# Feed-forward stages of a macaron layer: who clears, who rectifies and how PSUM is turned on the way out

## The chip, the core and the metric

One core of a Trainium2 chip. The metric is the device time of one execution, in microseconds (us), of this core; the median of the runs counts. The engines are named as in the profile: PE is TensorE (matmul), PEld its weight load, DVE is VectorE, ACT is ScalarE, POOL is GpSimd, SP is SyncE (here it issues the DMAs).

## What is computed

One macaron layer over x of 1 x 2048 x 128 in f32: a half-weighted feed-forward, attention, and the same feed-forward again, each behind a layer norm:

```python
x = x + 0.5 * ffn(layernorm(x))
x = x + attn(layernorm(x))          # 16 heads of 64, causal, RoPE, latent K and V
x = x + 0.5 * ffn(layernorm(x))
...
# ffn: groups of 32 tokens; in each group every one of 32 x 4 experts picks one token
logits = einsum('bgtd,des->bgtes', grouped, controller) + tie
perm = (logits == max(logits, over t))
dispatched = einsum('bgtd,bgtes->bgesd', grouped, perm)
inner = relu(einsum('bgesd,desf->bgesf', dispatched, f1) + bias)
intermediate = einsum('bgesf,esfd->bgesd', inner, f2)
out = einsum('bgesd,bgtes->bgtd', intermediate, perm)
```

## The kernel before

Each engine has a program of its own, written out by hand in order; engines wait for one another through semaphores. Tokens lie in 16 tiles of 128, four tiles to a chunk, four chunks. The feed-forward runs twice (`ffn(0)`, `ffn(1)`), with eight head pairs of attention between them.

**Opening of the first feed-forward.** SP loads x in four chunks. POOL writes the identity and mask tiles and then clears `blocks`, 128 x 2048 per chunk in four memsets (L482). ACT copies the half identity and half mask (L1032, L1033), which only attention uses. DVE takes statistics per chunk (bn_stats L1188, bn_aggr L1191, the add of eps L1193), ACT takes the square root (L982, with a table load), DVE the reciprocal (L1199) and the normalised `xn` (L1202). PE turns `xn` (L613), ACT copies it out (L986), PE makes the logits (L620), DVE adds the tie, takes the maximum and compares (L1210, L1214, L1216: `choose`). Between, PE turns attention's weights (L579 to L590), which ACT copies out (L952, `copy_turned_weights`).

**Dispatch.** Per chunk PE turns the choice (L630). Its four 32-row bands go into the diagonal of `blocks`: three by ACT (L998), one by DVE (L1225). PE multiplies a tile of `xn`, in a high and a low part, with its `blocks` (L658, L660) into one of four banks of PSUM. The result, 128 x (4 x 128), is copied into `dispT`, even tiles by ACT (L1005), odd tiles by DVE (L1232). The copy reads PSUM in a row and writes SBUF one element per 256 bytes. Before every later chunk ACT also rounds the high part of `xn` (L991), and POOL takes the low part (L488).

**Rectifying.** PE makes `inner` in four quarters q of 64 matmuls each, in four banks (L689). DVE adds the bias (L1268). `hidden` lies in the memory of `dispT`. In it, 32 of 128 rows of each quarter-set hold values and the rest must be zero, so that one matmul can serve four expert sets: POOL clears a quarter once its matmuls are done (L495, `zero_hidden`), then ACT rectifies sets 0 and 1 (L1044), DVE sets 2 and 3 (L1276), 32 rows each. In the first feed-forward PE also has matmuls of attention's value weights here (L598, `value_weights(1)`), and ACT copies these out between its second and third quarter.

**Second product and combining.** For j in 0..15 PE makes two matmuls (L707) into bank j % 4; even j are copied out by ACT (L1054), odd j by DVE (L1281), into `interT`. These copies too write one element per 512 bytes. PE waits for the copy of j - 4 before it writes the bank again. Then PE turns `interT` (L732), ACT and DVE copy `inter` (L1058, L1302), PE combines (L722), DVE adds to x (L1286).

**Attention and its last unit.** Each head pair has four units (query blocks) of 4, 8, 12 and 16 steps. A step: PE scores (L860, L862), ACT exp (L1128), POOL sums rows (L555), PE values (L843). In the last unit of the last pair a table `EARLY` fits the opening of the second feed-forward between the steps: DVE clears `blocks` (L1403); `ln` at step 1 (chunks 0 and 1) and at step 10 (chunk 2) is statistics on DVE, `roots` on ACT (a table load, the square root, then exp's table again), and `normalize` on DVE; `turn`, `logits`, `choose`, `flip` follow at later steps. Chunk 3 is done behind attention.

Of the kernel before, what the change touches and what calls it, by code (L numbers as in the profile page):

```python
# [20 lines left out]
F32 = mybir.dt.float32  # L21
# [234 lines left out]
def macaron_kernel(nc, x_in, wq, w_kv_down, w_k_up, w_v_up, wo, controller, f1, bias, f2,  # L256
                   rope_cos, rope_sin, tie, out):
    persistent, ffn_memory, attn_memory = ExitStack(), ExitStack(), ExitStack()
    with persistent:
# [12 lines left out]
        rstd = sb("rstd", [P, NT])  # L272
        ident = sb("ident", [P, P])
# [5 lines left out]
        zero_col = sb("zero_col", [P, 1])  # L279
        tie_sb = sb("tie_sb", [P, GT])  # L280
# [70 lines left out]
        def sem(name):  # L351
# [8 lines left out]
        pool_const, halves_ready, zeroed, blocks_zeroed, hidden_zeroed, masked = map(  # L360
            sem, ["pool_const", "halves_ready", "zeroed", "blocks_zeroed", "hidden_zeroed", "masked"])
        wprep_mm, wprep_out = sem("wprep_mm"), sem("wprep_out")
# [3 lines left out]
        xn_hi_ready, xn_lo_ready = sem("xn_hi_ready"), sem("xn_lo_ready")  # L366
# [100 lines left out]
        def _(pool):  # L467
# [13 lines left out]
            for c in range(NC):  # L481
                nc.gpsimd.memset(blocks[:, TPC * c:TPC * c + TPC, :, :].bitcast(F32), 0.0).then_inc(blocks_zeroed, 1)  # L482
# [16 lines left out]
            zero_hidden(0)  # L499
# [65 lines left out]
            zero_hidden(1)  # L565
# [3 lines left out]
        def _(pe):  # L569
# [107 lines left out]
            def ffn(f):  # L677
# [272 lines left out]
        def _(act):  # L950
# [32 lines left out]

            def copy_xT(k, c):
# [8 lines left out]
            def copy_choice(f, c):  # L993
                act.wait_ge(perm_mm, NC * f + c + 1)
                act.wait_ge(blocks_zeroed, NC * f + c + 1)
                for r in range(3):
# [5 lines left out]
            def copy_dispatched(f, tiles):  # L1002
                for i in tiles:
                    act.wait_ge(disp_mm, NT * f + i + 1)
                    nc.scalar.copy(dispT[:, :, 4 * i:4 * i + 4].rearrange("p e r -> p r e"),  # L1005
                                   psum[:, dispatch_bank(f, i), :].rearrange("p (r e) -> p r e", r=QUADS)
                                   ).then_inc(disp_act, 1)

            def first_choice():
                for c in range(NC):  # L1010
                    roots(0, c)
                for c in range(NC):
                    copy_xT(0, c)
                    if c < 2:
                        high_parts_xn(0, c)
                copy_turned_weights()
# [10 lines left out]
            act.wait_ge(pool_const, 8)  # L1027
# [446 lines left out]
```

## Time and profile before

| | |
|---|---|
| median of 3 runs | 1139.93 us (1139.89 to 1142.7) |
| the profiled execution, its own time | 1140.09 us |
| its span, first to last instruction | 1138.4 us |
| mean granted TensorE clock | 0.941 of full speed |
| PE busy | 1025.8 us (90%) |
| DVE busy | 767.6 us (67%) |
| POOL busy | 704.9 us (62%) |
| ACT busy | 606.6 us (53%) |

1.7 us of the profiled execution lie around its span. Times in the rows are from the span's start. In a row of the timeline stand the start, the length, the engine, the line of the kernel, the operation, output and inputs with their shapes, the number of instructions merged, and in brackets the idle time of the engine just before with what ended it. A view of groups by line has the busy time and the mean duration in ns instead, and then the idle time.

### The profile page before, as it was taken

The page shows a single profiled execution, that of the slowest core. Times are in us where ns is not written, and L with a number is a line of the kernel's source. Part 1 is how long each engine was busy: PE and PEld are TensorE (multiplying, and loading weights), DVE is VectorE, ACT ScalarE, POOL GpSimd, SP SyncE. Part 2 cuts the span into 40 slices and gives each one's busy share as a digit, 9 for nine tenths or more (in the row PEclk, how much of TensorE's full clock was granted, in tenths as well). Part 3 has the DMA queues.
Part 4 walks back from the last instruction along what each step waited for, and adds up shares of the span by engine and source line. Part 5 has one row for each costly group of instructions (what it writes and reads, how often), then busy time and mean ns, then how long its engine had stood idle before and what let it go on. Part 6 is the DMA issues. An engine that isn't in the chain of part 4 may idle for free.

```text
span 1138.4 us, 19086 instructions
## 1 busy us (share of the span) xinstructions
PE 1025.8 (90%) x6334; PEld 612.0 (54%) x6334; DVE 767.6 (67%) x1251; ACT 606.6 (53%) x1163; POOL 704.9 (62%) x593
## 2 busy tenths in 40 slices
PE   4696689999999999999999999999999999997768
PEld 3575455545554555455545564655455646553447
DVE  8668677666766676667666756676757665755475
ACT  4755344754475447553654466446654664435544
POOL 3303246786677567857784778467847785775720
PEclk9995589999999999999999999899999999998989
DMA  8023320242024202420141015110602050200301
GB/s 244 2 75 80 86 56 1 56 111 56 2 56 111 55 0 56 111 55 0 44 122 40 15 28 138 27 28 3 157 8 54 0 144 23 56 1 1 126 24 38
DMA packets 40143, 65.23 MB, mean 57 GB/s; under 512 B 6721, under 2 KB 12065, under 8 KB 39841
## 3 DMA queue, kind: packets, MB, share of 16 engines
q1 hardware_dynamic: 40096, 64.64, 22.4%
q8 instruction: 26, 0.43, 0.2%
q14 instruction: 21, 0.16, 0.0%
HBM read 13.24 MB, written 1.05 MB: 13 GB/s over the span
## 4 chain that ended last, share of the span: by engine, by line
PE 71%; DVE 14%; ACT 5%; issue 4%; SPq 3%; DMA 3%; POOL 0%; DVEq 0%; ACTq 0%
PE psum L843 19%; PE psum L860 14%; PE psum L862 9%; PE psum L781 9%; DVE row_max L1355 4%; PE psum L824 4%; PE psum L811 3%; PE psum L707 3%; PE psum L768 3%; DMA k_sides<-parts 2%; ACT psum L1102 2%; SPq L435 1%; SPq L440 1%; DVE xn L1202 1%; ACT probs L1128 1%
## 5 line engine op out<-in xcount | busy, mean ns | idle before, releaser
L555 POOL TENSOR_TENSOR rowacc<-probs,rowacc 128x1024 f32<-128x1024 f32 (+3 forms) x264 | 521.7, 1976 | 81.9 <-ACT probs L1128 63.0
L1128 ACT ACTIVATE probs<-psum 128x512 f32<-128x512 f32 (+3 forms) x640 | 309.0, 531 | 372.3 <-PE psum L862 369.9
L1355 DVE TENSOR_REDUCE row_max<-psum 128x2 f32<-128x1024 f32 (+3 forms) x320 | 329.7, 1061 | 136.7 <-PE psum L781 82.5
L860 PE MATMUL psum<-q_sides,k_sides 128*128 128x512 f32 (+3 forms) x640 | 269.2, 425 | 15.7 <-ACT probs L1128 15.1
L843 PE MATMUL psum<-probs,latent 128*64 128x512 f32 (+3 forms) x1280 | 278.8, 558 | 0.0
L862 PE MATMUL psum<-q_sides,k_sides 128*128 128x512 f32 (+3 forms) x640 | 237.7, 375 | 0.0
L860 PEld LDWEIGHTS psum<-q_sides,k_sides 128*128 128x128 f32 x640 | 123.1, 192 | 115.8 <-ACT probs L1128 49.6
L781 PE MATMUL psum<-k_sides,q_sides 64*128 64x512 f32 (+3 forms) x640 | 143.7, 463 | 34.5 <-DVE row_max L1355 14.4
L555 POOL TENSOR_TENSOR rowacc<-probs 128x1024 f32<-128x1024 f32 x24 | 57.2, 2384 | 157.2 <-ACT probs L1128 157.2
L1102 ACT COPY psum<-psum 32x512 f32<-32x512 f32 x256 | 141.4, 552 | 15.3 <-PE psum L768 7.3
L843 PEld LDWEIGHTS psum<-probs,latent 128*64 128x64 f32 x1280 | 79.0, 138 | 119.5 <-issue 86.0
L781 PEld LDWEIGHTS psum<-k_sides,q_sides 64*128 64x128 f32 x640 | 61.7, 190 | 138.1 <-issue 107.9
L862 PEld LDWEIGHTS psum<-q_sides,k_sides 128*128 128x128 f32 x640 | 124.7, 195 | 11.5 <-issue 1.0
L1337 DVE TENSOR_TENSOR rope_a<-psum,cos_sb 128x512 f32<-128x512 f32 x64 | 45.2, 706 | 97.2 <-ACT psum L1102 95.4
L538 POOL TENSOR_SCALAR_AFFINE_SELECT probs<-probs 128x128 f32<-128x128 f32 x256 | 69.7, 298 | 65.3 <-ACT probs L1128 65.3
L1383 DVE SCALAR_TENSOR_TENSOR x_sb<-psum,rinv,x_sb 128x128 f32<-128x128 f32 x256 | 72.0, 344 | 38.2 <-PE psum L811 36.7
L824 PEld LDWEIGHTS psum<-ones_col,rowacc 128*128 128x128 f32 x512 | 60.9, 192 | 3.8 <-POOL rowacc L555 2.2
L824 PE MATMUL psum<-ones_col,rowacc 128*128 128x1 f32 x512 | 60.2, 247 | 0.0
L1110 ACT ACTIVATE q_sides<-psum 1x512 fp32r<-1x512 f32 x64 | 37.6, 588 | 34.5 <-PE psum L797 33.2
L1342 DVE TENSOR_TENSOR psum<-psum,rope_a 128x512 f32<-128x512 f32 x64 | 44.8, 700 | 7.0 <-DVE psum L1339 0.5
L1346 DVE CAST parts<-psum 128x512 fp32r<-128x512 f32 x64 | 44.2, 691 | 3.4
L811 PEld LDWEIGHTS psum<-w_out,o_sb 64*128 64x128 f32 x512 | 38.8, 227 | 13.5 <-issue 12.4
(110 smaller groups left out, 933.0 us busy)
## 6 DMA issues: line engine op xcount, KB each, us to landing
q_sides<-parts SPq DMA_DIRECT2D x64, 256.0 KB, 3.5
k_sides<-parts SPq DMA_DIRECT2D x64, 256.0 KB, 3.7
q_sides<-parts SPq DMA_DIRECT2D x64, 128.0 KB, 3.6
k_sides<-parts SPq DMA_DIRECT2D x64, 128.0 KB, 2.9
f_sb<-in_L_ffn_f_dram SPq DMA_DIRECT2D x2, 2048.0 KB, 9.1
x_sb<-in_L_attn_x_dram SPq DMA_DIRECT2D x4, 256.0 KB, 3.4
cos_sb<-in_rope_cos_dram SPq DMA_DIRECT2D x4, 256.0 KB, 4.9
sin_sb<-in_rope_sin_dram SPq DMA_DIRECT2D x4, 256.0 KB, 6.8
```

What stands on the lines that cost most here:

```text
L538: kept = nc.gpsimd.affine_select(out=slot[:, h, q0:q0 + P], in_=slot[:, h, q0:q0 + P], compare_op=ALU.is_ge, fill=0.0, base=0, pattern=[[1 ...
L555: nc.gpsimd.tensor_tensor(acc, slot[:, :, q0:512], before, ALU.add).then_inc(acc_done, 1)
L781: last = nc.tensor.matmul(psum[:, bank + 1 - h, 0:n], q_split[rows, h, q0:q0 + P], k_twice[rows, h, 512 * c:512 * c + n], start=True, stop ...
L811: last = nc.tensor.matmul(psum[:, bank + h, P * tt:P * tt + P], o_sb[rows, (b + 1) % 2, P * tt:P * tt + P], w_out[rows, :], start=True, st ...
L824: last = nc.tensor.matmul(psum[:, 7, TPC * h + tt:TPC * h + tt + 1], rowacc[:, b % 2, h, P * tt:P * tt + P], ones_col[:, :], start=True, s ...
L843: last = nc.tensor.matmul(psum[64 * h:64 * h + 64, 6, q0:512], latent[:, i, :], probs[:, (UNIT_START[b] + i) % 4, h, q0:512], start=i == 0 ...
L860: nc.tensor.matmul(psum[:, h, q0:512], k_twice[:, h, keys], q_split[:, h, cols], start=True, stop=False)
L862: done = nc.tensor.matmul(psum[:, h, q0:512], k_ones[:, h, keys], q_shift[:, h, cols], start=False, stop=True)
L1102: nc.scalar.copy(psum[to:to + 32, bank + 1, :], psum[of:of + 32, bank, :]).then_inc(turned_ready, 1)
L1128: nc.scalar.activation(probs[:, (UNIT_START[b] + i) % 4, h, q0:512], psum[:, h, q0:512], ACT.Exp, scale=DH ** -0.5).then_inc(exp_done, 1)
L1355: nc.vector.reduce_max(row_max[:, :, tt, blk % 2, c:c + 1], psum[:, 2 + 2 * turn:4 + 2 * turn, 0:n], AX_X).then_inc(duo_free[turn], 1)
L1383: added = nc.vector.scalar_tensor_tensor(out=tok, in0=psum[:, 2 + 2 * turn + h, P * tt:P * tt + P], scalar=rinv[:, TPC * h + tt:TPC * h + ...
```

## The change

Six things are done, all outside the loop over the head pairs:

1. POOL clears nothing of `blocks` and `hidden` any more. For the first feed-forward ACT clears chunks 0 and 1 of `blocks` by copies of a zero column (128 x 2048 each), DVE chunks 2 and 3 by memsets ahead of its statistics. ACT's copies of the half identity and half mask go behind the fourth `copy_xT`, ahead of the turned weights.
2. The relus write all 128 rows: each has a per-row factor, a column of `own_rows` that is 1 in the set's own 32 rows and 0 in the others, as ACT's scale and as DVE's multiplier. DVE makes `own_rows` first of all (five small memsets).
3. Of the four bands of `blocks`, ACT casts two, DVE two.
4. The copies into `dispT` and `interT` are turned: they write SBUF in order of address (runs of 4 and of 8 elements) and read PSUM with a stride (128 and 64 elements).
5. In the last unit `xn` of chunks 0 to 2 is made by ACT, as identity with scale `rstd` and bias `minus_mean`; DVE makes `minus_mean` (128 x 4) after the reciprocal.
6. In the first feed-forward ACT copies the value weights out behind quarter 0 and rounds `w_hi` behind quarter 3; PE waits for the former ahead of j = 2, not of j = 0.

```diff
-            for c in range(NC):
-                nc.gpsimd.memset(blocks[:, TPC * c:TPC * c + TPC, :, :].bitcast(F32), 0.0).then_inc(blocks_zeroed, 1)
...
-            def zero_hidden(f):
-
-                for q in range(4):
-                    pool.wait_ge(inner_mm, 4 * f + q + 1)
-                    nc.gpsimd.memset(hidden[:, 4 * q:4 * q + 4, :, :], 0.0).then_inc(hidden_zeroed, 1)
...
             def choice_copied(f, c):
-                pe.wait_ge(perm_act, 3 * (NC * f + c + 1))
-                pe.wait_ge(perm_dve, NC * f + c + 1)
+                pe.wait_ge(perm_act, 2 * (NC * f + c + 1))
+                pe.wait_ge(perm_dve, 2 * (NC * f + c + 1))
...
                     value_weights(1)
-                    pe.wait_ge(wprep_out, 14)
 
                 for j in range(NE // 2):
+                    if f == 0 and j == 2:
+                        pe.wait_ge(wprep_out, 14)
...
+            def normalize(c):
+
+                act.wait_ge(minus_mean_ready, c + 1)
+                for i in range(TPC * c, TPC * c + TPC):
+                    nc.scalar.activation(xn[:, i, :], x_sb[:, i, :], ACT.Identity, bias=minus_mean[:, i:i + 1],
+                                         scale=rstd[:, i:i + 1]).then_inc(xn_ready, 1)
...
-                    nc.scalar.copy(dispT[:, :, 4 * i:4 * i + 4].rearrange("p e r -> p r e"),
-                                   psum[:, dispatch_bank(f, i), :].rearrange("p (r e) -> p r e", r=QUADS)
+                    nc.scalar.copy(dispT[:, :, 4 * i:4 * i + 4],
+                                   psum[:, dispatch_bank(f, i), :].rearrange("p (r e) -> p e r", r=QUADS)
                                    ).then_inc(disp_act, 1)
...
+            act.wait_ge(pool_const, 6)
+            for c in range(2):
+                nc.scalar.copy(blocks[:, TPC * c:TPC * c + TPC, :, :].rearrange("p t r e -> p (t r e)"),
+                               zero_col[:, :].broadcast_to([P, TPC * QUADS * P])).then_inc(blocks_zeroed, 1)
...
                     for s in range(2):
-                        rows = slice(NF * s, NF * s + NF)
-                        nc.scalar.activation(hidden[rows, 4 * q:4 * q + 4, s, :],
-                                             inner[rows, 8 * q:8 * q + 8, :].rearrange("p (j e) g -> p j (e g)", e=2),
-                                             ACT.Relu).then_inc(inner_act, 1)
-                    if f == 0 and q == 1:
+                        nc.scalar.activation(hidden[:, 4 * q:4 * q + 4, s, :],
+                                             inner[:, 8 * q:8 * q + 8, :].rearrange("p (j e) g -> p j (e g)", e=2),
+                                             ACT.Relu, scale=own_rows[:, s:s + 1]).then_inc(inner_act, 1)
+                    if f == 0 and q == 0:
                         copy_value_weights(1)
-
+                    if f == 0 and q == 3:
                         act.wait_ge(wprep_out, 10)
                         nc.scalar.copy(w_hi[:, :, :], wall[:, :, 0, :]).then_inc(w_hi_ready, 1)
...
+                if k == 2 and c < 3:
+                    nc.vector.scalar_tensor_tensor(out=minus_mean[:, tiles], in0=meanvar[:, tiles, 0], scalar=-1.0,
+                                                   in1=rstd[:, tiles], op0=ALU.mult, op1=ALU.mult
+                                                   ).then_inc(minus_mean_ready, 1)
+                    return
...
             def first_choice():
+                for c in range(2, NC):
+                    nc.vector.memset(blocks[:, TPC * c:TPC * c + TPC, :, :].bitcast(F32), 0.0).then_inc(blocks_zeroed, 1)
...
-                        nc.vector.tensor_scalar_max(hidden[rows, 4 * q:4 * q + 4, s, :],
-                                                    inner[rows, 8 * q:8 * q + 8, :].rearrange(
-                                                        "p (j e) g -> p j (e g)", e=2), 0.0).then_inc(inner_dve, 1)
+                        nc.vector.tensor_scalar(hidden[:, 4 * q:4 * q + 4, s, :],
+                                                inner[:, 8 * q:8 * q + 8, :].rearrange("p (j e) g -> p j (e g)", e=2),
+                                                own_rows[:, s:s + 1], 0.0, ALU.mult, ALU.max).then_inc(inner_dve, 1)
```

DVE's copies into `dispT` and both engines' copies into `interT` are turned in the same way as the one shown.

## Rows read from the trace of the kernel before

**Rows 1.** The page's chain that ended last, shares of the span by engine.

```profile
PE 71%; DVE 14%; ACT 5%; issue 4%; SPq 3%; DMA 3%; POOL 0%; DVEq 0%; ACTq 0%
```

**Rows 2.** The timeline of the opening, DVE and POOL.

```profile
3.69 0.87 DVE L1188 BATCH_NORM_STATS2 stats<-x_sb 128x6 f32<-128x128 f32 x4 [3.69 <-DMA x_sb<-in_L_attn_x_dram]
...
4.87 4.77 DVE L1193 TENSOR_SCALAR var_eps<-meanvar 128x4 f32<-128x4 f32 x1
...
9.70 0.38 DVE L1191 BATCH_NORM_AGGREGATE meanvar<-stats 128x2 f32<-128x6 f32 x4
...
2.31 7.04 POOL L482 MEMSET blocks<- 128x2048 f32 x4
```

**Rows 3.** The timeline of the last unit, a DVE memset beside POOL's work.

```profile
1032.32 1.76 DVE L1403 MEMSET blocks<- 128x2048 f32 x1 [0.37 <-issue]
...
1029.63 4.87 POOL L555 TENSOR_TENSOR rowacc<-probs,rowacc 128x1024 f32<-128x1024 f32 x2 [7.40 <-ACT probs L1128]
```

**Rows 4.** Groups by line and shape, 0 to 135 us: busy, mean ns, idle before.

```profile
L1232 DVE COPY dispT<-psum 128x512 f32<-128x512 f32 x8 | 7.8, 1046 | 4.7 <-PE psum L660 4.7
L1005 ACT COPY dispT<-psum 128x512 f32<-128x512 f32 x8 | 7.7, 1057 | 0.1
...
L1302 DVE COPY dispT<-psum 128x512 f32<-128x512 f32 x8 | 5.4, 688 | 2.7 <-PE psum L732 2.7
...
L1058 ACT COPY dispT<-psum 128x512 f32<-128x512 f32 x8 | 4.7, 586 | 6.0 <-PE psum L732 6.0
...
L1032 ACT COPY half_ident<-ident_bf 64x128 bf16<-64x128 bf16 x4 | 1.2, 296 | 0.4 <-POOL causal_bf L478 0.3
```

**Rows 5.** The timeline of the first dispatch: PE at two chunk starts, ACT ahead.

```profile
36.02 0.47 PE L658 MATMUL psum<-blocks,xn_hi 128*128 128x512 f32 x1 [1.51 <-ACT dispT L1005]
...
40.04 0.47 PE L658 MATMUL psum<-blocks,xn_hi 128*128 128x512 f32 x1 [1.92 <-ACT dispT L1005]
...
23.87 1.07 ACT L952 COPY wall<-psum 128x512 f32<-128x512 f32 x2 [1.73 <-PE psum L579]
```

**Rows 6.** The timeline of PE, first feed-forward, around the relus.

```profile
45.48 3.42 PE L689 MATMUL psum<-dispT,f_sb 128*32 128x64 f32 x226
...
50.49 1.58 PE L598 MATMUL psum<-interT 64*64 64x128 f32 x16
55.82 15.76 PE L707 MATMUL psum<-dispT,f_sb 128*128 128x256 f32 x64 [3.75 <-ACT wv_wo L952]
```

**Rows 7.** The timeline of the second feed-forward around the relus: PE, DVE, POOL.

```profile
1095.86 3.00 PE L689 MATMUL psum<-dispT,f_sb 128*32 128x64 f32 x200 [1.19 <-DVE dispT L1232]
...
1104.97 16.95 PE L707 MATMUL psum<-dispT,f_sb 128*128 128x256 f32 x64 [4.16 <-DVE dispT L1276]
...
1098.96 5.86 DVE L1276 TENSOR_SCALAR dispT<-logits 32x512 f32<-32x512 f32 x2 [1.19 <-POOL dispT L495]
...
1108.83 0.87 DVE L1276 TENSOR_SCALAR dispT<-logits 32x512 f32<-32x512 f32 x2
...
1097.04 7.05 POOL L495 MEMSET dispT<- 128x2048 f32 x4 [7.79 <-PE psum L689]
```

**Rows 8.** The timeline of the last unit around the two layer norms.

```profile
1027.17 1.28 ACT L1128 ACT_TABLE_LOAD   x1
...
1027.40 1.11 DVE L1202 TENSOR_SCALAR xn<-x_sb,meanvar,rstd 128x128 f32<-128x128 f32 x4
...
1029.12 0.79 PE L860 MATMUL psum<-q_sides,k_sides 128*128 128x512 f32 x1 [5.34 <-ACT probs L1128]
...
1056.83 0.18 DVE L1199 RECIPROCAL rstd<-std 128x4 f32<-128x4 f32 x1 [4.36 <-ACT std L982]
1057.05 4.16 DVE L1202 TENSOR_SCALAR xn<-x_sb,meanvar,rstd 128x128 f32<-128x128 f32 x4
...
1061.01 0.58 PE L613 MATMUL psum<-ident,xn 128*128 128x128 f32 x2 [0.79 <-DVE xn L1202]
```

**Rows 9.** The timeline of PE, second dispatch, the last chunk's start.

```profile
1092.38 0.50 PE L658 MATMUL psum<-blocks,xn_hi 128*128 128x512 f32 x1 [0.84 <-ACT blocks L998]
```

More of the change, by code:

```diff
@@ L272, in macaron_kernel @@
         rstd = sb("rstd", [P, NT])
+        minus_mean = sb("minus_mean", [P, NT])
         ident = sb("ident", [P, P])
@@ L994, in copy_choice @@
                 act.wait_ge(perm_mm, NC * f + c + 1)
-                act.wait_ge(blocks_zeroed, NC * f + c + 1)
-                for r in range(3):
+                act.wait_ge(blocks_zeroed, NC if f == 0 else NC + c + 1)
+                for r in range(2):
                     rows = slice(GT * r, GT * r + GT)
@@ L1015, in first_choice @@
                         high_parts_xn(0, c)
+                act.wait_ge(pool_const, 8)
+                for half in range(2):
+                    of = slice(64 * half, 64 * half + 64)
+                    for h in range(2):
+                        to = slice(64 * h, 64 * h + 64)
+                        nc.scalar.copy(half_ident[to, half, :], ident_bf[of, :]).then_inc(halves_ready, 1)
+                        nc.scalar.copy(half_causal[to, half, :], causal_bf[of, :]).then_inc(halves_ready, 1)
                 copy_turned_weights()
@@ L1025, in first_choice @@
                 copy_value_weights(0)
-            act.wait_ge(pool_const, 8)
-            for half in range(2):
-                of = slice(64 * half, 64 * half + 64)
-                for h in range(2):
-                    to = slice(64 * h, 64 * h + 64)
-                    nc.scalar.copy(half_ident[to, half, :], ident_bf[of, :]).then_inc(halves_ready, 1)
-                    nc.scalar.copy(half_causal[to, half, :], causal_bf[of, :]).then_inc(halves_ready, 1)
+            act.wait_ge(pool_const, 6)
+            for c in range(2):
+                nc.scalar.copy(blocks[:, TPC * c:TPC * c + TPC, :, :].rearrange("p t r e -> p (t r e)"),
+                               zero_col[:, :].broadcast_to([P, TPC * QUADS * P])).then_inc(blocks_zeroed, 1)
             def ffn(f):
@@ L1053, in ffn @@
                     act.wait_ge(interT_mm, 16 * f + j + 1)
-                    nc.scalar.copy(interT[:, :, 8 * j:8 * j + 8].rearrange("p g c -> p c g"),
-                                   psum[:, j % 4, :].rearrange("p (c g) -> p c g", g=G)).then_inc(interT_act, 1)
+                    nc.scalar.copy(interT[:, :, 8 * j:8 * j + 8],
+                                   psum[:, j % 4, :].rearrange("p (c g) -> p g c", g=G)).then_inc(interT_act, 1)
                 for w in range(0, 16, 2):
@@ L1144, in pair_steps @@
                                     roots(2, *t[1:])
+                                    for c in range(t[1], t[1] + t[2]):
+                                        normalize(c)
                                 elif t[0] == "turn":
@@ L1183, in _ @@
         def _(dve):
+            nc.vector.memset(own_rows[:, :], 0.0).then_inc(own_rows_ready, 1)
+            dve.wait_ge(own_rows_ready, 1)
+            for quad in range(NS):
+                nc.vector.memset(own_rows[NF * quad:NF * quad + NF, quad:quad + 1], 1.0).then_inc(own_rows_ready, 1)
             def statistics(k, first, chunks=1):
@@ L1222, in copy_choice @@
                 dve.wait_ge(perm_mm, NC * f + c + 1)
-                dve.wait_ge(blocks_zeroed, NC * f + c + 1)
-                rows = slice(GT * 3, P)
-                nc.vector.tensor_copy(blocks[rows, 4 * c:4 * c + 4, 3, :],
-                                      psum[rows, choice_bank(f, c), :].rearrange("p (t e) -> p t e", t=TPC)
-                                      ).then_inc(perm_dve, 1)
+                dve.wait_ge(blocks_zeroed, NC if f == 0 else NC + c + 1)
+                for r in range(2, QUADS):
+                    rows = slice(GT * r, GT * r + GT)
+                    nc.vector.tensor_copy(blocks[rows, 4 * c:4 * c + 4, r, :],
+                                          psum[rows, choice_bank(f, c), :].rearrange("p (t e) -> p t e", t=TPC)
+                                          ).then_inc(perm_dve, 1)
             def copy_dispatched(f, tiles):
```

24 lines of the change are left out of this document (11 added, 13 removed).

## The prediction, made before the change was run

> **What bounds the kernel now.** I read the page's chain first: over the span PE carries 71% of what ended last, DVE 14%, ACT 5% [rows 1]. That is attention, which the change leaves alone. So I went to the chain in order of time and then to the timelines of 0 to 80 us and of 1018 us to the end, engine by engine, looking only for places where PE stands still or DVE hangs.
>
> The reader should see four such places. In the opening DVE's tiny add of eps (128x4) takes 4.77 us; it is let go when POOL's four memsets of `blocks` end at 9.35 [rows 2]. In the first dispatch PE stops 1.51 and 1.92 us ahead of two chunks, each time until ACT's copy into `dispT` has emptied a bank [rows 5]. At the relus DVE's first pair takes 5.86 us where a later pair takes 0.87, and again the end comes just after POOL's memsets (7.05 us) [rows 7]; PE waits 4.16 us for it, 3.75 us in the first feed-forward [rows 6, 7]. In the last unit PE waits 5.34 us for exp, because ACT stands behind statistics, square root and two table loads [rows 8].
>
> **The change part by part.** All sums are against the profiled execution: 1140.09 us, 1138.4 of it span.
>
> *Opening.* POOL's 7.04 us go, and with them the hang. DVE gets two memsets of 128x2048: 1.76 us each with 0.37 us ahead of it, 2.13 together [rows 3]. That row also shows that such a memset isn't held by POOL: it ran in full inside POOL's 4.87. With five small memsets from about 0.8 us on (0.1 to 0.18 each, the upper value a small DVE operation in rows 8), DVE is free at about 5.7, where x had let it start at 3.69. Statistics of chunk 0 need 1.2 us, those of chunk 1 0.8 more, so the aggregate of chunk 1 comes at 7.7 instead of 9.70 [rows 2]: 2.0 saved. ACT's two clears: no row has such a copy; four times L1058's 0.586 [rows 4] is 2.3 each at most, 1.2 at least if size cost half of that. At 1.9 each, from 2.1, plus the table load of 1.28, the root is possible at 7.2, where DVE first asks for it at 7.7. Bounds: 0.5 to 2.8 saved. The 8 half copies (0.30 each at most [rows 4]) move into ACT's idle 1.73 [rows 5] and overrun by up to 0.7; that is covered by DVE, which is in `choose` until 27.9 and now casts two bands of the first chunk. Without that cover it would cost 0.4.
>
> *First dispatch.* ACT's round per chunk is the 4.02 us between PE's two starts [rows 5]. It loses one band (about 0.6, as L1058) and, if a turned copy costs what a straight one does, twice 0.47 (1.057 to 0.586 [rows 4]): 2.5 us. DVE's round is two bands and two copies of 0.69, 2.8. PE's own work per chunk is some 2.5. So PE's stops of 1.51 and 1.92 go; late next is DVE's second band, which costs the first chunk some 0.2; a short stop ahead of the second chunk goes as well. I take 3.5 saved. No row here reads PSUM with a stride, so the turned copy is bounded by 0.586 (ACT) and 0.688 (DVE), both sides in a row, and upwards by double the present price, 2.1. I take the lower end, as what the four rows differ in is the stride of the write alone (L1058 and L1302 read the same PSUM, 512 elements), and that goes. At the present price 1.8 are saved (0.6 of each round).
>
> *A rule that speaks against this.* A copy that writes one element per 256 bytes takes 1046 ns on DVE where a straight one takes 688 [rows 4]. The Trainium skill (SBUF — State Buffer, Specifications (TRN2)) gives 16-byte lines for SBUF, with a penalty for each new line, and 8-byte lines for PSUM; the row agrees with the first. By the second, a read of PSUM with a stride of 256 or 512 bytes would meet a new line at every element, and the stride would only have moved; no row here shows such a read. What that would do to this kernel is worked out from rows as B and C below.
>
> *Relus, second feed-forward.* Before, PE's L689 starts at 1095.86 and L707 ends at 1121.92: 26.1 us. After, nothing waits for POOL. L689 takes 4.95 with a stop of its own. DVE's add starts 1.2 in; a quarter is then 0.7 for the add and 0.87 for two relus [rows 7], 1.6. The per-row factor shouldn't slow them: `xn` at L1202 has two such operands and takes 1.11 for four times 128 columns [rows 8]. ACT's relus, some 0.6 each like L1058's copies of 512 [rows 4], follow the adds: the fourth quarter ends at +8.1. L707 starts behind L689 at +5.0, stops at j = 4 for ACT's first copy of `interT` (+8.7), and then needs 12 times 0.86: +19.2. I take 6.5 saved, bounds 5.8 and 6.9.
>
> *Relus, first feed-forward.* L707 starts once L598 ends, 6.6 behind L689's start [rows 6]. But ACT, in order, now stands behind quarter 0 until L598 is done, copies the value weights (+7.2), does three quarters (3.8), rounds `w_hi` (0.4) and copies j = 0 (0.6): +12.1. PE stops there at j = 4, then 12 times 0.86: +22.6 against 26.1 [rows 6]. I take 3.4, bounds 2.9 and 3.7.
>
> *Smaller ends.* The last copy of `interT` in each feed-forward is on the path: 0.3 each. Second dispatch: one copy between DVE's steps (0.3), the last copy ahead of L689 (0.35), and 0.35 of PE's 0.84 at the last chunk [rows 9], as DVE's second band now ends there: 1.0 together.
>
> *Last unit: a cost.* ACT gets the identities between its root and exp's table, and exps queue behind them, and PE behind exps. At step 1: reciprocal 0.18 [rows 8], `minus_mean` 0.2, hand-overs 0.1, then 8 identities of 128x128. Nearest row: L1032, also SBUF to SBUF with 128 columns, 0.30 [rows 4]; upper end L1058's 0.59, lower 0.2. So +2.9 on the path, since the table load at 1027.17 moves back by all of it and PE was waiting [rows 8]. At step 10: 0.5 and 1.2 on ACT, but PE no longer waits for DVE's normalising, which took 4.16 beside POOL [rows 8]; net +0.7, the give-back being PE's 0.79 and a little. Together +3.6, bounds +2.3 and +7.0.
>
> The Trainium skill (ScalarE: Activation LUTs, What ACT_TABLE_LOAD costs) states about 93 ns more for each per-row operand. By it, as an estimate, twelve identities with two such operands would add 1.5 to 2.2 us, and the time would be near 1128.5. No row before has such an ACT operand.
>
> **Sum.** First feed-forward -2.0 -3.5 -3.4 -0.3 = -9.2; last unit +3.6; second feed-forward -1.0 -6.5 -0.3 = -7.8. Together -13.4: 1126.7 for the profiled execution. The median of the runs shown lies 0.16 lower, so 1126.5.
>
> **The rivals.** (B) *The turned copies keep their price of 1.05*, the stride in PSUM costing what the one in SBUF did. Dispatch saves 1.8, the smaller ends 0.3, the relu stages 0.45 less each: 3.9 worse, 1130.4. For it: no row has the read. Against: what differs in rows 4.
>
> (C) *Slower: the turned copies cost double, 2.1.* ACT's round in the dispatch becomes 5.5, 8.0 worse than forecast over three chunks; in L707's stage two j need 1.73 on PE but 2.1 on the copy, 3.7 worse each time; the ends lose 6.1. Together 21.5: 1148. It decides from about 1.55 us per copy on; below that the relus pay for it. For it speaks only that PSUM could dislike strides more than SBUF; against it that SBUF's own stride of 256 bytes cost 1.5 to 1.8 times [rows 4].
>
> (D) *ACT in the last unit costs more*: identities at 0.59, upper end. 12 times 0.29 worse: 1130.0. For it: two per-row operands, unpriced here.
>
> (E) *The opening gives nothing*: clears and table load on ACT last as long as POOL's memsets, and DVE waits for the root. 1128.5. This is also the case that POOL wasn't the holder there; against it, two stretches end with POOL [rows 2, 7].
>
> **How the numbers follow.** Forecast 0.60, B 0.16, D 0.10, C 0.08, E 0.06. The low end takes the better bounds (-2.8, -3.7, -6.9, +2.3) and something for overlap: 1121.5. The high end is B with half of D: 1133.5. C and the far tails stay outside. A measurement of this kernel tells about 0.3%, 3.4 us. Forecast, B, D and E are all faster by more; of C, 0.03 falls near break-even. So faster 0.92, same 0.03, slower 0.05.
>
> **What would show it.** Right: L1193 at 0.17 us near 6.9; copies L1005, L1232, L1054 and L1281 near 0.6 to 0.7; no stop of PE at L658 over 0.5 in the first dispatch; PE going from L689 to L707 without a gap in the second feed-forward, with one stop behind j = 3; the wait at L860 in the last unit grown from 5.3 to about 8. Wrong: turned copies over 1 us; DVE relus over 0.5 each; a root that DVE waits for; or identities over 0.4.

## The result, and the profile after

The changed kernel takes 1133.68 us (median of six runs, 1129.91 to 1136.36), the kernel before 1139.91 beside it: a ratio of 0.995, interval 0.9932 to 0.9967. That is faster by 6.2 us where 13.4 were forecast, and just above the upper end of the range. The profiled execution took 1129.91 us, the shortest of its six, with a span of 1128.2. Cut at the same instructions, the two spans compare so (us):

| stretch | before | after | change | forecast |
|---|---|---|---|---|
| start to first logits matmul (L620, now L612) | 16.04 | 14.01 | -2.0 | -2.0 |
| to first L689, now L681: first dispatch | 29.44 | 27.59 | -1.85 | -3.5 |
| to first L732, now L725: relus, `interT` | 27.30 | 24.07 | -3.2 | -3.7 |
| to the first attention score | 59.8 | 60.2 | +0.4 | 0 |
| attention, to the row-sum reciprocal in the last unit's step 1 | 888.2 | 884.5 | -3.7 | 0 |
| last unit, from that reciprocal to the first dispatch matmul | 51.49 | 60.77 | **+9.3** | **+3.6** |
| second dispatch | 23.58 | 21.80 | -1.8 | -1.0 |
| relus, `interT` | 27.25 | 20.03 | -7.2 | -6.8 |
| rest | 15.29 | 15.27 | 0 | 0 |

Attention is code that the change leaves alone; over the thirteen profiles of this study it took 883.8 to 892.0 us, so its -3.7 is spread between executions. Without it the spans differ by 6.5, close to the median's 6.2. So two rows miss, the last unit by 5.7 and the first dispatch by 1.65. What the second feed-forward gives, 9.0, the last unit takes.

The parts that came as forecast. The timeline of the opening, DVE and ACT:

```profile
1.89 1.76 DVE L1254 MEMSET blocks<- 128x2048 f32 x1 [0.49 <-issue]
4.03 1.76 DVE L1254 MEMSET blocks<- 128x2048 f32 x1 [0.38 <-issue]
6.83 0.17 DVE L1203 TENSOR_SCALAR var_eps<-meanvar 128x4 f32<-128x4 f32 x1
7.69 0.36 DVE L1201 BATCH_NORM_AGGREGATE meanvar<-stats 128x2 f32<-128x6 f32 x4
2.10 3.70 ACT L1036 CAST blocks<-zero_col 128x2048 fp32r<-128x2048 f32 x2
7.11 0.20 ACT L975 ACTIVATE std<-var_eps 128x4 f32<-128x4 f32 x1
```

The add of eps is down from 4.77 to 0.17 us, and the aggregate of chunk 1 comes at 7.69 where it came at 9.70 [rows 2]. ACT's two clears take 1.85 each, and the root isn't late. Groups by line and shape, 0 to 125 us (busy, mean ns, idle before):

```profile
L1248 DVE COPY dispT<-psum 128x512 f32<-128x512 f32 x8 | 5.3, 689 | 2.0 <-PE psum L652 1.9
...
L1298 DVE COPY interT<-psum 128x512 f32<-128x512 f32 x8 | 5.5, 692 | 11.0 <-PE psum L700 11.0
...
L1057 ACT COPY interT<-psum 128x512 f32<-128x512 f32 x8 | 4.6, 586 | 6.5 <-PE psum L700 6.5
...
L1005 ACT COPY dispT<-psum 128x512 f32<-128x512 f32 x8 | 4.5, 588 | 3.2 <-PE psum L652 3.2
```

The turned copies cost what a straight one does: 586 to 588 ns on ACT and 689 to 692 on DVE, where they were 1057 and 1046 [rows 4]. The timeline of the second feed-forward around the relus, PE and DVE:

```profile
1092.90 3.00 PE L681 MATMUL psum<-dispT,f_sb 128*32 128x64 f32 x200 [0.88 <-DVE dispT L1248]
...
1094.88 0.88 DVE L1293 TENSOR_SCALAR dispT<-logits,own_rows 128x512 f32<-128x512 f32 x2
...
1097.06 0.99 PE L681 MATMUL psum<-dispT,f_sb 128*32 128x64 f32 x56 [1.16 <-issue]
1097.97 14.08 PE L700 MATMUL psum<-dispT,f_sb 128*128 128x256 f32 x64
```

The first pair of relus takes 0.88 us instead of 5.86, and PE goes from L681 to L700 without the stop of 4.16 [rows 7]. L700's 64 matmuls then take 14.08 us at a granted clock of 1.00; before, L707 took 16.95, and its first 6.03 us, straight behind the stop, had 0.54. So 2.9 of the 7.2 came by PE's clock.

The parts that did not. The first dispatch, in the timeline (ACT, DVE, PE), and then in a view by stretches, whose columns are busy time of each engine, the granted clock and DMA:

```profile
24.54 2.38 ACT L998 CAST blocks<-psum 32x512 fp32r<-32x512 f32 x4
25.87 2.87 DVE L1241 CAST blocks<-psum 32x512 fp32r<-32x512 f32 x4
27.39 0.47 PE L650 MATMUL psum<-blocks,xn_hi 128*128 128x512 f32 x1 [2.41 <-ACT blocks L998]
...
36.15 0.47 PE L650 MATMUL psum<-blocks,xn_hi 128*128 128x512 f32 x1 [0.46 <-ACT dispT L1005]
```

```profile
25.00:28.00 3.00, 0.61 (x2) 0.49 (x3) 2.87 (x5) 1.84 (x4) 0.00 (x0) 0.97 0.11 32
28.00:31.00 3.00, 3.00 (x10) 2.31 (x9) 1.60 (x4) 1.32 (x3) 0.00 (x0) 0.50 0.00 0
```

The stops of 1.51 and 1.92 us [rows 5] are gone as forecast (0.46 is left at the last chunk). But PE, which had stood still for 2.41 us ahead of the first chunk, ran its ten matmuls at a granted clock of 0.50, the 1.2 GHz level. The first chunk lasts 3.9 us, to 31.26. The last unit, in the timeline of ACT and PE:

```profile
1017.14 3.19 ACT L981 ACTIVATE xn<-x_sb,minus_mean,rstd 128x128 f32<-128x128 f32 x8 [0.45 <-DVE minus_mean L1212]
1020.35 1.28 ACT L1131 ACT_TABLE_LOAD   x1
...
1022.29 0.80 PE L853 MATMUL psum<-q_sides,k_sides 128*128 128x512 f32 x1 [8.98 <-ACT probs L1131]
...
1044.46 0.63 PE L622 MATMUL psum<-ident,permT 128*128 128x128 f32 x4 [1.88 <-DVE permT L1231]
...
1053.89 1.65 ACT L981 ACTIVATE xn<-x_sb,minus_mean,rstd 128x128 f32<-128x128 f32 x4 [1.04 <-DVE minus_mean L1212]
...
1057.50 0.50 PE L853 MATMUL psum<-q_sides,k_sides 128*128 128x512 f32 x1 [3.51 <-ACT probs L1131]
```

PE's wait for exp grew from 5.34 [rows 8] to 8.98 at step 2, and there are two more stops: 1.88 us for DVE's compare (`permT`, L1231), which the forecast doesn't have, and 3.51 at step 11. DVE and POOL around that compare, in the timeline:

```profile
1038.54 1.42 DVE L1241 CAST blocks<-psum 32x512 fp32r<-32x512 f32 x2 [6.00 <-PE psum L622]
1039.99 0.69 DVE L1225 TENSOR_TENSOR logits<-psum,tie_sb 128x512 f32<-128x512 f32 x1
1040.72 0.69 DVE L1229 TENSOR_REDUCE best<-logits 128x16 f32<-128x512 f32 x1
1041.44 2.88 DVE L1231 TENSOR_TENSOR permT<-logits,best 128x512 f32<-128x512 f32 x1
...
1038.89 4.88 POOL L548 TENSOR_TENSOR rowacc<-probs,rowacc 128x1024 f32<-128x1024 f32 x2 [1.63 <-ACT probs L1131]
```

The compare takes 2.88 us. The second of POOL's two row sums began at 1041.41, 0.03 us ahead of it, and ended at 1043.77; the compare ends 0.55 behind that. The kernel before has it behind one cast of 0.70 instead of two in 1.42. It starts 0.55 before a row sum ends there and takes 1.09, as DVE and POOL in its timeline show:

```profile
1047.88 1.09 DVE L1216 TENSOR_TENSOR permT<-logits,best 128x512 f32<-128x512 f32 x1
...
1046.05 2.38 POOL L555 TENSOR_TENSOR rowacc<-probs,rowacc 128x1024 f32<-128x1024 f32 x1 [1.64 <-ACT probs L1128]
```

### The profile page after: what moved, and what is told of

Same layout as the page of the kernel before. It is cut to its first block, busy times and chain, and to the rows that moved or that the text cites. A ratio compares the mean times of both kernels' runs of the same rounds, so it can differ in the third digit from the quotient of the medians.

```text
span 1128.2 us, 19071 instructions
## 1 busy us (share of the span) xinstructions
PE 1019.1 (90%) x6334; PEld 604.6 (54%) x6334; DVE 748.0 (66%) x1257; ACT 596.7 (53%) x1169; POOL 683.0 (61%) x581
## 4 chain that ended last, share of the span: by engine, by line
PE 70%; DVE 15%; ACT 5%; issue 4%; SPq 3%; DMA 2%; DVEq 0%; ACTq 0%
PE psum L836 19%; PE psum L853 14%; PE psum L855 9%; PE psum L774 9%; DVE row_max L1372 4%; PE psum L817 4%; PE psum L804 3%; PE psum L761 3%; DMA k_sides<-parts 2%; PE psum L700 2%; ACT psum L1105 2%; SPq L437 2%; SPq L442 1%; DVE xn L1217 1%; ACT probs L1131 1%
## 5 line engine op out<-in xcount | busy, mean ns | idle before, releaser
L1105 ACT COPY psum<-psum 32x512 f32<-32x512 f32 x256 | 141.4, 552 | 15.4 <-PE psum L761 7.3
L817 PE MATMUL psum<-ones_col,rowacc 128*128 128x1 f32 x512 | 60.2, 247 | 0.0
L1365 DVE TENSOR_TENSOR parts<-psum,parts 128x512 fp32r<-128x512 f32 x64 | 44.2, 691 | 2.2
```

What stands on the lines that cost most here:

```text
L817: last = nc.tensor.matmul(psum[:, 7, TPC * h + tt:TPC * h + tt + 1], rowacc[:, b % 2, h, P * tt:P * tt + P], ones_col[:, :], start=True, s ...
L1105: nc.scalar.copy(psum[to:to + 32, bank + 1, :], psum[of:of + 32, bank, :]).then_inc(turned_ready, 1)
```

## The experiments

Two theories of the last unit's 9.3: **the identities**, that is ACT's work and its wait for `minus_mean` delay exp at both layer norms, and nothing else costs; **the second band**, that is DVE's second cast, which comes ahead of `choose` in step 6 of the last unit's schedule, puts the compare behind POOL. The table has what decides, counted from the row-sum reciprocal of each profile (us). In e1, e4 and e9 the way from step 11 to the dispatch is some 2 us shorter, because PE kept its clock there (last section), so the upper three rows and the end are the ones to compare there.

| | before | after | e1 | e2 | e4 | e5 | e9 |
|---|---|---|---|---|---|---|---|
| exps of step 2 | 7.68 | 11.31 | 7.67 | 11.31 | 11.69 | 11.30 | 11.31 |
| exps of step 10 | 33.41 | 39.91 | 36.34 | 36.41 | 36.95 | 36.41 | 39.86 |
| exps of step 11 | 37.32 | 46.52 | 40.25 | 42.83 | 43.35 | 42.82 | 43.78 |
| first dispatch matmul | 51.49 | 60.77 | 52.41 | 57.09 | 55.52 | 57.07 | 55.93 |
| end of the span | 117.61 | 117.87 | 111.41 | 122.47 | 113.97 | 114.09 | 116.01 |

**e1_no_act_norm**: the changed kernel, DVE normalises all chunks as before.

```diff
-                if k == 2 and c < 3:
-                    nc.vector.scalar_tensor_tensor(out=minus_mean[:, tiles], ...
-                    return
...
-                                    for c in range(t[1], t[1] + t[2]):
-                                        normalize(c)
```

> The changed kernel with DVE normalising all chunks of the last unit again, as before. Theory 1 (the last unit is where the gain was lost: in the two profiles everything between the row-sum reciprocal of its first step and the first dispatch matmul is 9.3 us longer after than before): 7 to 9 us under the changed kernel, about 1125 to 1127, and that stretch back at some 51.5 us. Theory 2 (the last unit costs the 3.6 us that were forecast, and the rest is attention varying from run to run): about 1130, stretch some 57 us. Theory 3 (DVE's normalising hangs behind POOL once all else is earlier): no gain, 1133 to 1135.

Measured 1125.92 against 1136.93, ratio 0.9892 (0.9854 to 0.9929). Its timeline, ACT, PE and DVE:

```profile
1020.27 1.28 ACT L1124 ACT_TABLE_LOAD   x1
...
1022.21 0.80 PE L853 MATMUL psum<-q_sides,k_sides 128*128 128x512 f32 x1 [3.83 <-ACT probs L1124]
...
1041.40 2.88 DVE L1217 TENSOR_TENSOR permT<-logits,best 128x512 f32<-128x512 f32 x1
...
1053.08 1.58 DVE L1203 TENSOR_SCALAR xn<-x_sb,meanvar,rstd 128x128 f32<-128x128 f32 x4
```

Normalising on DVE brings the exps of step 2 back to 7.67 and shortens the way from the reciprocal to the end by 6.5 us. But the compare still takes 2.88, and the exps of step 10 are still 2.9 later than before: the identities alone are not enough.

**e2_only_act_norm**: the kernel before with ACT's normalising alone (the lines that e1 takes out, put in).

```diff
+                                    for c in range(t[1], t[1] + t[2]):
+                                        normalize(c)
```

> The kernel before with this one part alone: ACT normalises chunks 0 to 2 in the last unit. Theory 1: 7 to 9 us slower than before, 1147 to 1149. Theory 2: 3 to 4 us slower, 1143.5. Theory 3 (it helps by itself, since DVE no longer stands beside POOL): same or faster.

1146.08, ratio 1.0071 (1.0045 to 1.0097): by itself this part costs 8 us (5 to 11), and in its profile 4.9 from the reciprocal to the end. Timeline of ACT, PE and DVE:

```profile
1029.25 3.18 ACT L989 ACTIVATE xn<-x_sb,minus_mean,rstd 128x128 f32<-128x128 f32 x8 [0.45 <-DVE minus_mean L1212]
...
1034.39 0.80 PE L861 MATMUL psum<-q_sides,k_sides 128*128 128x512 f32 x1 [7.46 <-ACT probs L1136]
...
1052.79 1.11 DVE L1231 TENSOR_TENSOR permT<-logits,best 128x512 f32<-128x512 f32 x1
```

The exps of step 2 are at 11.31 as in the changed kernel, and with one band on DVE the compare takes 1.11: the two costs are separate. The profile also lost 1.25 us in the first dispatch, which this part doesn't touch: PE stood still for 2.22 us ahead of the first chunk and had a granted clock of 0.60 over the next 4.3.

**e4_bands_3_1**: the changed kernel, ACT casts three bands, DVE one.

```diff
-                for r in range(2):
+                for r in range(3):
...
-                for r in range(2, QUADS):
+                for r in range(3, QUADS):
```

> The changed kernel with three bands of blocks cast by ACT and one by DVE, as before. Theory 4 (the second band on DVE delays the first chunk of the dispatch, TensorE stands 2.4 us and then runs its matmuls at 0.43 us instead of 0.235): the first dispatch matmul 0.8 us earlier and the four matmul pairs of that chunk in 1.9 instead of 3.2 us, so up to 2 us less there, given back in part by 0.6 us more on ACT in each later chunk: 0 to 1.5 us faster in all. Rival (ACT's round per chunk is what counts, as forecast): 1 to 2 us slower.

1128.01, ratio 0.9904 (0.987 to 0.9937). The expectation looked at the first dispatch. Its fourth chunk starts at 36.09, as in the changed kernel (36.15): PE kept its clock there, and ACT's third band took back what that gave. The gain of some 5 us is in the last unit: the exps of step 11 are 3.2 earlier, and 2.1 more come behind them. Timeline of DVE and POOL:

```profile
1048.46 1.08 DVE L1231 TENSOR_TENSOR permT<-logits,best 128x512 f32<-128x512 f32 x1
...
1046.61 2.38 POOL L548 TENSOR_TENSOR rowacc<-probs,rowacc 128x1024 f32<-128x1024 f32 x1 [1.64 <-ACT probs L1131]
```

Here the compare starts 0.53 us before a row sum ends, and ends 0.55 behind it.

**e5_choose_first**: the changed kernel, in step 6 the choice ahead of the casts.

```diff
-6: [("flip", 0), ("choose", 1)],
+6: [("choose", 1), ("flip", 0)],
```

> The changed kernel, with one swap in EARLY at step 6 of the last unit: DVE does `choose` of chunk 1 ahead of its two band casts of chunk 0, not behind them. Theory 5 (the second band on DVE made the compare L1231 start 0.7 us later, so that it hung 2.88 us beside two row sums of POOL, after which TensorE stood 1.9 us and ran at the low clock): the compare takes 0.7 to 1.1 us, the stretch from the row-sum reciprocal to the first dispatch matmul shrinks by 2 to 3 us from 60.8, the kernel is 2 to 4 us faster than the changed one. Rival (that stretch of the 3/1 split was shorter because of the clock or of the attention alone): the compare still hangs, or the stretch stays at 60 us.

1129.55 against 1140.22, ratio 0.991 (0.9887 to 0.9934). Timeline of DVE:

```profile
1042.19 0.69 DVE L1231 TENSOR_TENSOR permT<-logits,best 128x512 f32<-128x512 f32 x1
1042.92 1.42 DVE L1241 CAST blocks<-psum 32x512 fp32r<-32x512 f32 x2
```

The same compare on the same data takes 0.69 us: no row sum is under way when it starts. POOL's next one starts 0.26 into it and takes 2.66 us where others take some 2.38. The last unit is 3.7 shorter than in the changed kernel, and the exps of step 10 are 3.5 earlier, with both bands still on DVE. So it isn't the second band's 0.7 us of DVE that cost, but where it put the compare: the second band is a cost of its own beside the identities.

**e3_old_copies**: the changed kernel, the copies not turned.

```diff
-                    nc.scalar.copy(dispT[:, :, 4 * i:4 * i + 4],
-                                   psum[...].rearrange("p (r e) -> p e r", r=QUADS)
+                    nc.scalar.copy(dispT[:, :, 4 * i:4 * i + 4].rearrange("p e r -> p r e"),
+                                   psum[...].rearrange("p (r e) -> p r e", r=QUADS)
```

(and likewise DVE's and those into `interT`)

> The changed kernel with the copies into dispT and interT written as before (SBUF with the stride, PSUM in a row). If the turn was worth what the forecast said: 3.9 us slower than the changed kernel, about 1137.5. If the clock of TensorE and the second band on DVE bound the dispatch, and the copies in the second product are covered by matmuls: 1 to 2 us slower, 1135.

1136.59, ratio 0.9987 (0.9963 to 1.0012): about 4.2 us behind the changed kernel by the ratios. Groups by line and shape, first feed-forward:

```profile
L1248 DVE COPY dispT<-psum 128x512 f32<-128x512 f32 x8 | 7.8, 1052 | 0.2
...
L1005 ACT COPY dispT<-psum 128x512 f32<-128x512 f32 x8 | 7.8, 1059 | 0.4 <-PE psum L652 0.3
```

The stretches of both feed-forwards are 0.3, 0.75, 1.2 and 0.7 longer, 2.9 together. The 0.3 of the first dispatch sets this profile, in which PE kept its clock there, against one in which it did not. Against e10, which kept it too, it is 1.7 (27.90 to 26.24), and the sum 4.3. So the turned copies are worth some 4 us, and the price of rival B, 3.9, was about right.

**e8_relu_only**: the kernel before with the relus of the change alone (factors in `own_rows`, no clearing of `hidden`, value weights and `w_hi` moved).

```diff
-                    nc.gpsimd.memset(hidden[:, 4 * q:4 * q + 4, :, :], 0.0).then_inc(hidden_zeroed, 1)
...
-                        nc.vector.tensor_scalar_max(hidden[rows, 4 * q:4 * q + 4, s, :],
+                        nc.vector.tensor_scalar(hidden[:, 4 * q:4 * q + 4, s, :],
+                                                inner[...], own_rows[:, s:s + 1], 0.0, ALU.mult, ALU.max)
```

> The kernel before with the relu part alone (factors per row, no clears of hidden by POOL, value weights copied behind quarter 0). From the profile of the changed kernel with the old copies: 2.5 us in the first feed-forward and 6.5 in the second, so 9 us faster than before, ratio 0.992; no DVE relu over 0.5 us and no wait of TensorE between L689 and L707 in the second. Rival (it wasn't POOL's memset that held DVE): the first pair of relus still takes over 2 us.

1132.83, ratio 0.9931 (0.9906 to 0.9956), about 7.9 us: as much as the whole change or more (the intervals overlap). The second relu stretch takes 20.73 (-6.5, the forecast's own number), the first 25.48 (-1.8, where 3.4 were forecast). PE's clock fell in that stretch (0.50 from 51.6 to 55.0 us); e3, with the same relus and copies and no fall there, took 24.82.

**e10_pool_clears**: the changed kernel, POOL clears `blocks` for the first feed-forward as before.

```diff
+            for c in range(NC):
+                nc.gpsimd.memset(blocks[:, TPC * c:TPC * c + TPC, :, :].bitcast(F32), 0.0).then_inc(blocks_zeroed, 1)
...
-                nc.scalar.copy(blocks[...], zero_col[:, :].broadcast_to([P, TPC * QUADS * P])
...
-                    nc.vector.memset(blocks[...].bitcast(F32), 0.0).then_inc(blocks_zeroed, 1)
```

> The changed kernel with POOL clearing `blocks` again in the first feed-forward, nothing on ACT or DVE for it. Forecast: the add of eps hangs until 9.4 to 9.7 us again, the first logits matmul starts at 16.0 instead of 14.0, and no later stretch changes: 2 us slower than the changed kernel. Rival (what is saved in the opening is lost again by the first dispatch): the fourth dispatch chunk starts at 36 us all the same.

1135.16 against 1137.0, ratio 0.9977 (0.9961 to 0.9993). Timeline of DVE and PE:

```profile
5.04 4.60 DVE L1200 TENSOR_SCALAR var_eps<-meanvar 128x4 f32<-128x4 f32 x1
...
29.42 0.47 PE L652 MATMUL psum<-blocks,xn_hi 128*128 128x512 f32 x1 [1.53 <-ACT blocks L1000]
...
36.83 0.47 PE L652 MATMUL psum<-blocks,xn_hi 128*128 128x512 f32 x1 [0.58 <-ACT dispT L1007]
```

The hang is back, and the first logits matmul is at 16.04, the time of before: the opening's 2.0 are POOL's memsets. In this profile PE's clock did not fall at the first dispatch: from the first to the fourth chunk's start it took 7.4 us instead of the changed kernel's 8.8, and the whole stretch from the first logits to the first inner matmul 26.2, which is 3.2 below the kernel before. So the expectation that no later stretch changes missed: at the fourth chunk 0.7 of the 2.0 was left (36.83 against 36.15), as its rival had it in part.

**e9_norm_act_01**: the changed kernel, ACT normalises chunks 0 and 1, DVE chunk 2 at step 10.

```diff
-                if k == 2 and c < 3:
+                if k == 2 and c < 2:
...
-                                    for c in range(t[1], t[1] + t[2]):
+                                    for c in range(t[1], min(2, t[1] + t[2])):
```

> The changed kernel, but chunk 2 (step 10 of the last unit) normalised by DVE again; ACT keeps chunks 0 and 1. Of the 6.2 us that ACT's identities cost the exps, 3.6 should belong to step 1 and 2.6 to step 10, of which TensorE's wait for DVE's normalising gives back 0.8 to 1.0. So: exp's first instruction 1.3 us behind the end of the root at step 10 instead of 4.0, the last unit 1.5 to 2.6 us shorter than 60.8. Rival (the move was worth it for this chunk, since DVE hangs beside POOL for 4 us): the unit stays at 60.8 or grows.

1131.03, ratio 0.9946 (0.9922 to 0.9971): no different from the changed kernel. Timeline of ACT and DVE, and the stretch of PE's next stop in the view by stretches:

```profile
1052.55 0.20 ACT L975 ACTIVATE std<-var_eps 128x4 f32<-128x4 f32 x1
1052.77 1.28 ACT L1131 ACT_TABLE_LOAD   x1
...
1053.00 1.59 DVE L1217 TENSOR_SCALAR xn<-x_sb,meanvar,rstd 128x128 f32<-128x128 f32 x4
```

```profile
1069.00:1081.00 12.00, 8.92 (x33) 5.86 (x34) 6.27 (x25) 3.86 (x6) 1.27 (x1) 0.64 0.67 199
```

Exp's table loads straight behind the root, and the last unit is 4.8 shorter (2.7 up to step 11, 2.1 behind it). But in 1069 to 1081 us PE was granted 0.64, and the second dispatch is 3.0 longer (24.77 against 21.80), so that 1.9 is left at the end. What step 10's part is worth in time, this run leaves open.

**e6_norm_dve_bands_3_1**: e1 and e4 together.

```diff
-                for r in range(2):
+                for r in range(3):
...
-                                        normalize(c)
```

> The changed kernel with both suspects undone: DVE normalises, ACT casts three bands. If the two costs add up (6.2 us for ACT's identities, 2.9 for the hang): the last unit back at 51 to 52 us and the whole 14 to 15 us under the kernel before, ratio 0.987. If either is no cost by itself: no better than the better of the two alone, 0.989 to 0.990.

1124.57, ratio 0.9865 (0.9833 to 0.9898). The last unit is 51.50, that of the kernel before (51.49): with both parts undone the whole 9.3 is gone.

**e7_norm_dve_bands_mixed**: as e6, but with two bands on DVE for chunks 1 to 3 of the first feed-forward.

```diff
+def act_bands(f, c):
+    return 2 if f == 0 and c > 0 else 3
...
-                for r in range(2):
+                for r in range(act_bands(f, c)):
```

> As the last one, but in the first feed-forward chunks 1 to 3 keep two bands on each engine; chunk 0 there and the whole second feed-forward have three on ACT. Theory 4 (only the first chunk is hurt by DVE's second band, the later ones gain from it): the fourth dispatch chunk starts 1 to 1.7 us earlier than the 36.1 us of both other splits, in all 15 to 16 us under the kernel before. Rival (the clock falls anyway): no gain over the 3/1 split.

1123.55, ratio 0.9852 (0.9818 to 0.9886). Timeline of PE, the first and the fourth chunk:

```profile
26.83 0.50 PE L654 MATMUL psum<-blocks,xn_hi 128*128 128x512 f32 x1 [1.39 <-ACT blocks L995]
...
34.27 0.47 PE L654 MATMUL psum<-blocks,xn_hi 128*128 128x512 f32 x1 [0.57 <-ACT dispT L1002]
```

PE's stop ahead of the first chunk is 1.39 us instead of 2.41, the clock stays, and the fourth chunk starts 1.9 earlier than in the changed kernel and 2.2 earlier than in e6. This version beats both kernels, the one before by some 16.7 us; its lead of about 1.5 over e6 lies inside the intervals.

**e11_mixed_choose_first**: e7 with the choice ahead of the casts.

```diff
-6: [("flip", 0), ("choose", 1)],
+6: [("choose", 1), ("flip", 0)],
```

> The mixed split with DVE normalising, and `choose` of chunk 1 ahead of the casts of chunk 0. If the hang of the compare is gone with one band already (1.09 us in that kernel), there is at most 0.4 us to gain: the same time, ratio 0.985. If the compare's start is still on the path of TensorE: 0.5 to 1 us less in the last unit.

1122.77 against 1137.0, ratio 0.9856 (0.9827 to 0.9884): nothing beyond e7. The compare takes 0.69 instead of 1.09, and the last unit 51.19 instead of 51.21. With one band on DVE the order doesn't matter.

## Why the prediction was right or wrong

**The step that failed: the last unit at +3.6.** It was +9.3, and the three pieces, up to the exps of step 11, add up to 9.2:

- *Step 1, priced +2.9, measured +3.63* (exps of step 2 at 11.31 instead of 7.68, in the changed kernel and in e2). The mechanism was right, the size of an identity was not: 0.30 was taken from a copy without per-row operands, and eight take 3.19 us, 0.40 each. Here the rival D's sort of cost came about, at a third of D's excess.
- *Step 10, priced +0.7, measured +2.7.* ACT's part was put at 0.5 and 1.2; it waited 1.04 for `minus_mean` (0.76 on DVE, ending 0.02 behind a row sum of POOL that had begun 1.6 earlier) and then took 1.65, so the table load starts 2.7 behind the root's end instead of at once. A give-back of 1.0 was set against it because PE no longer waits for DVE's normalising. It did not come: from the exps of step 11 to the dispatch it is 14.25 us against 14.17. PE loses its 0.79 of waiting and still runs the logits at half clock (0.56 in 1058 to 1064).
- *DVE's second band in the last unit, not priced at all, measured +2.9.* The prediction weighed the second band in the two dispatches alone. The same function also runs in the last unit's schedule, in front of `choose`. There it moves the compare 0.7 us back, which is enough to have it start 0.03 us behind a row sum of POOL and wait for the whole of it, where it had waited for the last 0.55 of one. e5 shows that it is this order, e2 and e4 that it is the band.

The identities can be read against the Trainium skill (ScalarE: Activation LUTs, What ACT_TABLE_LOAD costs): 186 ns + 0.833 ns per element, about 93 more for each per-row operand, and about 93 of overlap between neighbours. For 128 elements with two operands that gives, as an estimate, 479 ns for one and 386 from one to the next. The trace agrees: the mean over the twelve is 480 ns, and eight take 3.19 us. What the prediction worked out from that page, 1.5 to 2.2 us for twelve, lies somewhat above the 1.24 that they cost over 0.30 each.

The compare reads two operands in SBUF, the add at L1225 one in SBUF and one in PSUM. Beside the same work of POOL the add takes 0.69 us and the compare 2.88. The Trainium skill (SBUF — State Buffer, Terms and SBUF: two separate sides) describes a port pair that DVE and GpSimd hold by turns for a whole instruction, among others when DVE has two SBUF inputs and GpSimd's operation reads SBUF too. The trace agrees: the compare ends 0.55 behind POOL's row sum, and where none is under way when it starts (e5) it takes 0.69 and the row sum is the one that gets longer, 2.66 for 2.38.

**The second step: the first dispatch at -3.5, measured -1.85.** The rounds of ACT and DVE were sized rightly: the stops ahead of the chunks fell, and in e10, where PE kept its clock, the stretch gave 3.2. But the step "late next is DVE's second band, which costs the first chunk some 0.2" missed what came with it. PE stood still for 2.41 us and then ran at the 1.2 GHz level for some 3 us.

Such a fall stands in four of the six profiles where DVE casts two bands of the first chunk in the changed order (not in e3 and e10), and in none of the four where it casts one in that order (e4, e6, e7, e11). Its cost is 1.35 by e10. The length of the stop sets the two groups apart: it was 2.36 to 2.52 us in the four, 1.53 in e3 and e10, and 1.38 to 1.39 where DVE casts one band. In e3 and e10 PE came to the turning of the first chunk's choice 0.9 us later, counted from the first logits matmul; the chunk itself started at the same time. And e2, with one band in the old order, had a stop of 2.22 and the fall as well. So the second band is a part of it only: it puts the chunk's start at 13.4 us behind the first logits matmul, where one band has 12.7 to 13.2, and the rest of the longer stop is PE's coming earlier. That the long stop made the clock fall is argued, as no run varied the stop alone.

**What held.** The opening at -2.0, and its cause (e10); so E falls. The turned copies at the price of a straight one (0.586 to 0.692, and e3); so B and C fall. The relus of the second feed-forward: -7.2 with the last copy, forecast -6.8, and -6.5 in e8. The stop behind j = 3 that the forecast had there did not come. The ends of the second dispatch gave 1.8 instead of 1.0. The relus of the first feed-forward, with the last copy, gave 3.2 instead of 3.7: PE goes on at j = 4 once ACT is through, as forecast, at a stop of 0.32 only, and the timeline shows PE's first sixteen matmuls stretched rather than a stop.

```profile
48.66 5.22 PE L700 MATMUL psum<-dispT,f_sb 128*128 128x256 f32 x16
54.20 10.60 PE L700 MATMUL psum<-dispT,f_sb 128*128 128x256 f32 x48 [0.32 <-ACT interT L1057]
```

(The timeline of PE in the changed kernel; the 48 matmuls take 0.22 each, the first sixteen 0.33.)

Its granted clock was 0.71 over the sixteen. In e6 and e10, at 1.00, they take 3.72 us, and PE then stops for 1.94 and 1.93: it is ACT's copy that PE goes by, as forecast. This stretch took 23.66 to 25.47 us over the nine profiles with these relus and copies, longest where the clock fell in the 48 matmuls, in e1, e5 and e7, so the gain was 1.8 to 3.6 us by the profile, and 3.2 in this one.

**Its sums.** Two of the prediction's sums are 0.2 too long: 8.7 and twelve times 0.86 are 19.0, not 19.2, and 12.1 and the same are 22.4, not 22.6. And "B with half of D" is 1130.4 and 1.75, so 1132.15, where 1133.5 was written as the high end. None of this changes which step failed.

Of the signs that the prediction named, the eps at 0.17 and the copies at 0.6 to 0.7 came as written; PE's wait at exp was 9.0 where "about 8" stood. Two spoke against it: a stop of PE at the first dispatch matmul of 2.41, where none over 0.5 was to be, and identities over 0.4 (480 ns).

## What to carry to other kernels

When a function gets an instruction more, look up every place of the schedule that calls it, and price it there by what is queued behind it: the same second cast let the fourth chunk of the first dispatch start 2.2 us earlier (e7 against e6) and cost 2.9 us where it moved a compare behind GpSimd. Don't give ACT work that stands between a root and the next exp if PE waits for that exp: each identity of 0.40 us was on the path in full, while DVE did the same work beside it. And where a change has many parts, time them singly: here the relus alone brought 7.9 us and the whole change 6.2 (their intervals overlap), and without the two parts that lost it was 15.4 (e6, by its ratio).

## What the runs showed of the hardware that was not expected

- An operation of DVE with two SBUF inputs took 0.69, 1.09 or 2.88 us with the same data, by when it met POOL's adds. After the 2.88, PE had stood still for 1.88 us, and its granted clock was 0.66 over the next 5 us and 1.00 in the 8 before. The view by stretches of the changed kernel:

```profile
1036.00:1044.40 8.40, 6.54 (x26) 3.30 (x26) 5.64 (x5) 4.69 (x9) 6.63 (x4) 1.00 0.01 2
1044.40:1049.40 5.00, 4.94 (x16) 2.09 (x17) 2.71 (x11) 2.24 (x4) 4.86 (x3) 0.66 0.01 2
```

- A stretch at half clock behind step 11 (matmuls of 128x384 at 0.53 us instead of 0.34) stands in ten of the thirteen profiles, the one before among them, and not in e1, e4 and e9. In these three the way from step 11 to the dispatch is 12.2 us instead of 14.2 to 14.4. In e1 and e9 the second dispatch is then 1.6 and 3.0 longer than in the changed kernel; in e4 it is as long as in e6, which has the stretch. What decides it isn't settled. One stretch can so show a gain that the next gives back, and the time from a mark to the end of the span is the safer reading.
- Reading PSUM with a stride of 256 or 512 bytes cost ACT and DVE nothing (586 and 689 ns for 512 elements), while writing SBUF with such a stride cost 1.8 and 1.5 times as much [rows 4].
